# Opening radial layers released ahead of the node table, early constants, and other unread products between two edge stages

**Profile.** One profiled execution on the slowest core, in us unless ns is written; L12 is line 12 of the kernel. 1 busy time (PEld: TensorE's weight loads), 2 busy tenths in 40 slices (PEclk: granted clock), 3 DMA queues, 4 the chain that ended last, 5 costly groups with the idle time before them and its releaser, 6 DMA issues.

```text
span 1534.3 us, 39888 instructions
## 1 busy us (share of the span) xinstructions
PE 1282.5 (84%) x13438; PEld 750.4 (49%) x13438; DVE 945.4 (62%) x2528; ACT 568.8 (37%) x1858; POOL 956.0 (62%) x1004
## 2 busy tenths in 40 slices
PE   3578788878888887788888989898889889876999
PEld 1245555555455555554344444444444445433567
DVE  5555656553445554545567776776776776768783
ACT  3233433333333433332334544454445433233510
POOL 0677777777777777750777777777777777730000
PEclk9698998989899999989989999999999999997999
DMA  7332333333332333325333343334333334320001
GB/s 231 104 89 69 82 76 81 75 82 82 83 76 76 110 83 110 76 55 199 113 111 109 110 115 112 113 113 113 113 112 112 114 111 114 113 85 0 1 18 37
DMA packets 80157, 144.88 MB, mean 94 GB/s; under 512 B 25531, under 2 KB 34267, under 8 KB 79449
## 3 DMA queue, kind: packets, MB, share of 16 engines
q0 software_dynamic: 40000, 81.98, 20.2%
q1 hardware_dynamic: 39960, 60.38, 13.1%
HBM read 136.04 MB, written 6.24 MB: 93 GB/s over the span
## 4 chain that ended last, share of the span: by engine, by line
PE 42%; POOL 16%; issue 15%; DVE 14%; DMA 6%; ACT 4%; DVEq 2%; SPq 0%; POOLq 0%; PEldq 0%; ACTq 0%; PEld 0%
POOL ring L459 14%; PE ps L1115 6%; PE ps L1088 5%; PE ps L1101 5%; DMA ring<-mtab,src 4%; DVE arena L1591 4%; PE ps L877 4%; PE ps L1271 4%; PE ps L1262 4%; POOL arena L470 3%; PE ps L1137 2%; PE ps L893 2%; DVE arena L1589 2%; ACT wfT L662 2%; PE ps L1124 2%
## 5 line engine op out<-in xcount | busy, mean ns | idle before, releaser
L470 POOL DMA_INDIRECT arena<-utab,src x500 | 475.1, 950 | 208.2 <-issue 142.4
L459 POOL DMA_INDIRECT ring<-mtab,src x500 | 480.7, 961 | 196.5 <-issue 187.4
L1448 DVE TENSOR_TENSOR arena<-ps,ring 128x1024 f32<-128x1024 f32 x125 | 153.0, 1224 | 232.3 <-PE ps L877 225.3
L1591 DVE TENSOR_TENSOR arena<-ps,arena 128x768 f32<-128x768 f32 x250 | 226.4, 947 | 0.0
L650 ACT ACTIVATE arena<-ps 128x512 f32<-128x512 f32 x195 | 117.4, 602 | 265.7 <-PE ps L1088 258.3
L1101 PE MATMUL ps<-arena 64*128 64x256 f32 x1008 | 144.3, 405 | 72.6 <-DVE arena L1591 71.9
L1115 PE MATMUL ps<-arena 128*8 128x128 f32 (+1 forms) x4000 | 172.6, 317 | 0.0
L1101 PEld LDWEIGHTS ps<-arena 64*128 64x128 f32 x1008 | 88.1, 187 | 142.7 <-issue 101.3
L877 PE MATMUL ps<-arena,ring 128*64 128x128 f32 x2000 | 153.9, 302 | 0.0
L1115 PEld LDWEIGHTS ps<-arena 128*8 128x8 f32 x4000 | 100.4, 93 | 85.7 <-issue 59.0
L1589 DVE TENSOR_TENSOR arena<-ps,arena 128x512 f32<-128x512 f32 x125 | 86.4, 691 | 87.6 <-issue 45.8
(11 more groups left out here) (251 smaller groups left out, 1796.8 us busy)
## 6 DMA issues: line engine op xcount, KB each, us to landing
arena<-in_eaT SPq DMA_DIRECT2D x125, 256.0 KB
ring<-mtab,src POOLq DMA_INDIRECT x500
arena<-utab,src POOLq DMA_INDIRECT x500
arena<-in_rbf SPq DMA_DIRECT2D x132, 32.0 KB
utab<-arena SPq DMA_DIRECT2D x4, 512.0 KB, 3.8
ring<-in_fw SPq DMA_DIRECT2D x2, 1024.0 KB, 7.0
XT<-in_xT SPq DMA_DIRECT2D x2, 1000.0 KB
out<-XT SPq DMA_DIRECT2D x15, 128.0 KB, 1.7
```

Source lines behind the costliest of these rows:

```text
L459: pool.indirect_dma_start(MR[:, n % 4, k, 0:H], None, mtab, bass.IndirectOffsetOnAxis(ap=src[:, 4 * n + k:4 * n + k + 1], axis=0)).then_in ...
L470: pool.indirect_dma_start(G1[:, n % NSLOT, k, :], None, utab, bass.IndirectOffsetOnAxis(ap=src[:, 4 * n + k:4 * n + k + 1], axis=0)).then_ ...
L1448: dve.tensor_tensor(RM[:, n % 2, :, :, :], ps[:, 1, 0:P].rearrange("p (t q) -> p t q", t=4).unsqueeze(3).broadcast_to([P, 4, KH, WIN]), SW ...
L1591: return dve.tensor_tensor(q[:, :, 3 * part - 2:3 * part + 1, :], tp[:, :, part + 1:part + 2, :].broadcast_to([P, 4, 3, H]), x[:, :, 1:4, ...
```

**Timings so far.**

| | before |
|---|---|
| time, median of 3 (lowest to highest) | 1533.91 us (1530.84 to 1542.2) |
| time of the profiled execution | 1536.12 us |
| span of its trace | 1534.3 us |
| TensorE busy | 1282.5 us, 84% |
| GpSimd busy | 956.0 us, 62% |
| VectorE busy | 945.4 us, 62% |
| ScalarE busy | 568.8 us, 37% |
| mean granted TensorE clock | 0.93 |
| second stage's gathers (500) | 475.1 us busy, 950 ns each |

**Computes.**

```python
xn = _layernorm(x, axis=-1)                       # x: 2000 x 256, after the first layer
up0 = h0 @ W_up0                                  # h0, h1: the parts of xn
up1 = jnp.einsum('ncx,cd->ndx', h1, W_up1)
r = jax.nn.silu(edge_rbf @ M1)                    # 64000 x 16 -> 64000 x 64
r = jax.nn.silu(r @ M2)
r = jax.nn.silu(r @ M3)
tpw = (r @ M4).reshape(-1, 4, C)                  # 64000 x 256
x0 = up0[snd]
x1 = up1[snd]
m0e = tpw[:, 0] * x0 * sh0[:, None] + tpw[:, 3] * jnp.einsum('ecx,ex->ec', x1, sh1) * inv3
m1e = tpw[:, 1][:, :, None] * x0[:, :, None] * sh1[:, None, :] + tpw[:, 2][:, :, None] * x1 * sh0[:, None, None]
msg0 = jax.ops.segment_sum(m0e, rcv, num_segments=n)
msg1 = jax.ops.segment_sum(m1e, rcv, num_segments=n)
...
q, k, v = jnp.split(jnp.einsum('bnc,fc->bnf', x, Wqkv), 3, axis=-1)   # x: xn again
```

**Change tried.** The opening layers no longer wait for the table, the node columns and the accumulator; those waits stand before the first `weights` and after it. The request for the first radial inputs is released before the open chunk. The second stage's constants are loaded ahead of the node columns. The table's last store is issued by ScalarE instead of SP. Clearing `acc1` and the copy of `base` stand ahead of the open chunk, and the centring of `wkv1` lies inside it, after steps 8 and 17. The unread products are laid out anew: 6 of 256 columns instead of 5 at steps 4 and 13, one more at steps 0, 2, 9 and 18, and the 7 of 500 columns behind the chunk are gone.

```diff
@@ sync
             sp.wait_ge(S["s_xnd"], npass * (16 * CQ))
             sp.sem_inc(S["s_step"], 1)
+            for d_, n_ in ((wkv1.rearrange("p k c -> p (k c)"), "wkv1"), (wq1.rearrange("p k c -> p (k c)"), "wq1"),
+                           (woT.rearrange("p k c -> p (k c)"), "woT"),
+                           (m1, "m1"), (m2, "m2"), (m3, "m3"), (m4, "m4"), (mask64, "mask64")):
+                ld(d_, A[n_], "s_w1")
             for c in range(CQ):
                 sp.dma_start(YT[:, :, QN * c:QN * c + QN],
                              xnd[:, c * 2 * QN:(c + 1) * 2 * QN].rearrange("p (k n) -> p k n", k=2)
                              ).then_inc(S["s_yt"], 16)
-            for d_, n_ in ((wkv1.rearrange("p k c -> p (k c)"), "wkv1"), (wq1.rearrange("p k c -> p (k c)"), "wq1"),
-                           (woT.rearrange("p k c -> p (k c)"), "woT"),
-                           (m1, "m1"), (m2, "m2"), (m3, "m3"), (m4, "m4"), (mask64, "mask64")):
-                ld(d_, A[n_], "s_w1")
...
             sp.dma_start(shv.rearrange("p t k -> p (t k)"), A["sh"]).then_inc(S["s_yt"], 16)
-            store_up(npass * CQ, CQ)
-            sp.wait_ge(S["s_utab"], npass * (16 * CQ) + 16)
-            sp.sem_inc(S["s_step"], 1)
-            sp.wait_ge(S["s_yt"], UT)
             with sp.Fori(0, npass) as j:
                 sp.wait_ge(S["s_mlp"], j * MLPS + 9)
@@ scalar
+            act.wait_ge(S["s_moe"], npass * 8)
+            act.sem_inc(S["s_step"], 1)
+            act.memzero(acc1[:, 1:NA, :]).then_inc(S["s_acc1"], 1)
             for s in range(22):
                 chunk(npass * CQ, CQ, s)
+            act.wait_ge(S["s_upr"], npass * (2 * CQ) + 2)
+            act.sem_inc(S["s_step"], 1)
+            act.dma_start(utab[QN * CQ:NPAD, :].rearrange("(t p) h -> p t h", p=P),
+                          YC.rearrange("p (t d) -> p t d", d=D)).then_inc(S["s_utab"], 16)
...
-            act.memzero(acc1[:, 1:NA, :]).then_inc(S["s_acc1"], 1)
             act.sem_inc(S["s_ev"], 2)
@@ tensor
             spin(8)
             pe.wait_ge(S["s_base"], 1)
+            pe.sem_inc(S["s_mlp"], 9)
             for s in range(22):
                 chunk(npass * CQ, CQ, s)
                 if s in (4, 13):
-                    spin(5, 256)
-
-            spin(7)
+                    spin(6, 256)
+                if s in (0, 2, 9, 18):
+                    spin(1, 256)
+
             pe.wait_ge(S["s_w1"], 16 * NLOAD["s_w1"])
-            pe.wait_ge(S["s_wc"], 2)
-            pe.wait_ge(S["s_upr"], npass * (2 * CQ) + 2)
-            pe.wait_ge(S["s_utab"], npass * (16 * CQ) + 16)
-            pe.wait_ge(S["s_yt"], UT)
-            pe.wait_ge(S["s_acc1"], 2)
             pe.sem_inc(S["s_kvt1"], 1)
-            pe.sem_inc(S["s_mlp"], 9)
             pe.sem_inc(S["s_turn"], 1)
             pe.sem_inc(S["s_seg1"], 2)
...
                     layer(j, at, o, layer_)
                     spin(1, 256)
+                pe.wait_ge(S["s_acc1"], 2)
                 weights(j, 0, 0, 0)
+                pe.wait_ge(S["s_wc"], 2)
+                pe.wait_ge(S["s_upr"], npass * (2 * CQ) + 2)
+                pe.sem_inc(S["s_step"], 1)
+                pe.wait_ge(S["s_yt"], UT)
                 for o in range(NO):
@@ vector
             dve.drain().then_inc(S["s_base"], 1)
 
+            dve.memset(acc1[:, 0:1, :], 0.0)
+            link(dve.tensor_copy(base[:, :], LO[:, :]))
             for s in range(22):
                 chunk(npass * CQ, CQ, s)
-            dve.wait_ge(S["s_w1"], 16 * NLOAD["s_w1"])
-            for k in range(2):
-                centre(wkv1[:, k, :], 16, 64)
-            dve.sem_inc(S["s_wc"], 1)
-            link(dve.tensor_scalar(m4[:, 192:256], m4[:, 192:256], 3.0 ** -0.5, None, ALU.mult))
-            dve.memset(acc1[:, 0:1, :], 0.0).then_inc(S["s_acc1"], 1)
+                if s == 8:
+                    dve.wait_ge(S["s_w1"], 16 * NLOAD["s_w1"])
+                    centre(wkv1[:, 0, :], 16, 64)
+                    dve.tensor_scalar(m4[:, 192:256], m4[:, 192:256], 3.0 ** -0.5, None,
+                                      ALU.mult).then_inc(S["s_acc1"], 1)
+                if s == 17:
+                    centre(wkv1[:, 1, :], 16, 64)
+                    dve.sem_inc(S["s_wc"], 1)
             dve.wait_ge(S["s_acc1"], 2)
-            link(dve.tensor_copy(base[:, :], LO[:, :]))
-            dve.wait_ge(S["s_utab"], npass * (16 * CQ) + 16)
             dve.wait_ge(S["s_yt"], UT)
             dve.sem_inc(S["s_prod"], 3)
```

**Forecast.** GpSimd's back-to-back indirect gathers were taken to bound the second edge stage. Direct release 0.5, slot stop 1.0 and clock 1.4 sum to 2.9 us off the chain, for 1531 us, range 1526 to 1537.

**After the run.** Run time stayed within half a per cent, down by 0.34%.

| | before | after |
|---|---|---|
| time, median of 20 runs each, beside each other | 1536.07 us | 1529.53 us (1525.66 to 1534.96) |
| ratio, 95% interval | | 0.9966 (0.9953 to 0.9978) |
| time of the profiled execution | 1536.12 us | 1530.48 us |
| span of its trace | 1534.3 us | 1528.7 us |
| gathers of the second stage, busy | 475.1 us | 475.9 us |

The kernel became faster by 0.34%: 0.0034 x 1536 = 5.2 us, between 3.4 and 7.2. The busy sums of the engines do not show the gain (TensorE 1282.5 and 1285.1 us). It is found by following GpSimd's gathers.

The account below looks back on a forecast made before the run.

Parts of the forecast that it names:

- The gathers set the pace: Second edge stage: GpSimd's indirect gathers, one each 1.23 us, five hundred some 620 us, bound it, not the radial layers.
- the weights came near 734: Opening on TensorE: products end at 723.4, layers take about 10 us, so first weights near 734, some 6 us earlier.
- The unread products may hold the clock: Open chunk, step 11: eight products ran 6.42 us against 3.60 in the first stage; would give 2.8 us, 1.4 counted.
- One stop of 1.0 us goes: GpSimd before 745.15: three slots full before the first products had run, gathers stood 1.3 us; the 1.0 excess goes.
- The table's landing releases the gathers directly: Between table store and first gather: release no longer goes past VectorE's fill and copy, about 0.5 us.
- doing these two early gives nothing more: VectorE's clearing and copy, moved early, only fill waits of other engines and give no further gain.
- The way to the slower side: Open chunk: weights centred at step 8 land late, VectorE holds step 12, clock stays low, gathers start 3 us later: 1537 us.

**Why the prediction was right in its outcome and too small in its size.**

The main cause of the measured outcome, 0.9966 of the time before: the second edge stage ends when GpSimd's 500 back-to-back gathers end, and the change makes them start 3.75 us sooner after the open chunk's first product (30.09 against 33.84) and stop 1.79 us less (4.59 to 2.80 in the traces). Two parts of the change were needed for that, the new unread products in the chunk and the layers ahead of the table: with the old unread products put back into the changed kernel the time was 0.9988 of before, with the layers held until the table was there it was 1.0001. That the stops count is shown by the kernel before with nothing but a fourth slot for gathered rows: its gathers did not stop, took 626.49 us from first to last instead of 630.81, and it ran in 0.9958 of the time before (0.9940 to 0.9976).

1. The gathers set the pace, and an earlier opening on TensorE counts only as far as they start earlier or stop less: right. TensorE's first weights came 6.8 us earlier in the trace (733.73 against 740.54) and the time fell by 5.2. The pace was 1.25 us a gather, not the 1.23 read from a window of 100 us. That the weights came near 734, as forecast, is luck, as two misses cancelled: the chunk's products ended at 719.80 and not at 723.4, and the layers took 13.9 us and not 10, with a granted clock of 0.50 for the last 9.0 of them.

2. The unread products may hold the clock, worth 2.8 us, of which half was counted: the mechanism was right, the size wrong, and this is the term most off. In five traces of five with the new unread products TensorE's granted clock was 1.00 in the whole chunk, and the chunk took 25.84 to 25.92 us; in three of three with the old ones it fell and the chunk took 28.76 to 29.93. From before to after it went from 28.76 to 25.92, the whole 2.84 us.

3. One stop of 1.0 us goes, the one at the time when three slots were full before the first products had run: mis-sized. That stop, ahead of the thirteenth gather, was the first of six among the first 100 gathers, 2.72 us in all, and all six went. Later stops grew by 0.93, so 1.79 us were left.

4. The table's landing releases the gathers directly and not past VectorE's clearing of the accumulator and its copy of a base, for 0.5 us, and doing these two early gives nothing more: the path was right, the reason for the gain was not. In the kernel before VectorE worked off centring, clearing and copy from 719.70 to 728.17, and the first gather came 0.96 us after the copy's end. But the direct release is not what gained: with the copy and the wait for the table put back on VectorE behind the chunk, the changed kernel took 4.08 us from store to first gather (4.17 without), and its time was 0.9974 of before, not clear of the 0.9966 without. What gained the 0.91 us is that VectorE's list was done before the table was there; which of its parts had to move was not tried one by one.

5. The forecast added the terms as if each would pay by itself. They do not. With nothing but the new unread products in the kernel before, the chunk was 2.9 us shorter, yet the time was 1.0010 of before, as the gathers stopped for 8.59 us instead of 4.59. With the layers held until the table was there, and all else as changed, the gathers started as early and nothing was gained, with one stop of 7.65 us. In these two kernels the earlier gathers did not pay, as the products did not keep up; in the changed kernel the early layers see to that.

The sum of 0.5 + 1.0 + 1.4 = 2.9 us was low by the 1.4 in the clock, 0.8 in the stops and 0.4 in the release; the traces give 0.91 + 1.79 + 2.84 = 5.5 us. That the 1531 us lay near the 1529.53 measured is in part luck: it starts from 1533.91, and the kernel before took 1536.07 beside the changed one, from which 2.9 us less would be 1533.2. The chance of 0.94 for a change within 1% was well placed. The way to the slower side, weights centred late and step 12 held back, did not happen: in the changed kernel the first centring began at 704.70, and step 11 and the VectorE work of step 12 behind it lost nothing.

What stays open is why no gain of the new unread products alone was measured, even with four slots. With both, the time was 0.9979 of before, with four slots alone 0.9958. The chunk was 3.74 us shorter in the trace; VectorE's list took back 1.14 of that and stops 1.92, but twelve runs of each do not separate the two kernels. Open is also whether the held layers alone lost the gain, as the 7 unread products that stood ahead of the layers before were not put back with them.

**What to carry to other kernels.**

When one engine issues transfers back to back for a whole stage, write the time as its first start plus its stops, and price each part of a change in those two only. Count the slots before anything else: one more slot alone was worth about as much here (6.4 us, between 3.7 and 9.2) as the whole change (5.2, between 3.4 and 7.2). And look at what else has to end by the start: in the kernel before VectorE's late list of set-up work ended last, by 0.9 us, so work that fills other engines' waits can itself be on the path.

**What the runs showed of the hardware.**

The clock. In the kernel before, TensorE had been busy 3.75 of 5.41 us and then 4.46 of 6.49 us ahead of step 11, with no idle gap over 1.34 us between two products, and the granted clock fell (0.57 over step 11, where 1.00 is 2.4 GHz and 0.50 is 1.2). In the changed kernel it had been busy 5.02 of 5.42 and 5.08 of 6.29 us there, and the clock stayed at 1.00. In the two other kernels with the old unread products the clock fell earlier in the chunk, at step 2, whose products took 3.78 and 3.62 us instead of 1.98. The Trainium skill's page "TensorE: Matmul & The Clock Gate", section "Part 1: The HAM clock gate", also has just these two levels, set by how busy the array has been; the traces agree on the levels (0.50 and 1.00 in the windows above), and the busier stretch kept the higher one.

Behind the chunk, where the changed kernel leaves out the 7 products of 500 columns, it has the lower clock. TensorE was busy 1.77 of 4.17 us between the store and the first gather, and from there to the first weights the clock was 0.50. In the four kernels without these 7 products that last stretch ran at 0.50 to 0.58; in the four with them, where TensorE was busy all the time between store and first gather, at 0.85 to 1.00. In the changed kernel this cost the gathers nothing, as the thirteenth came after the usual 0.30 us. That the missing products are the reason is likely and not shown, as those four kernels also share the other moves of the change; the changed kernel with the 7 products kept was not run.

The gathers stopped at two fixed places. In every trace with three slots there is a stop ahead of the 114th and of the 330th gather, 0.14 to 1.84 us beyond the usual, that is not put down to VectorE's products. Timeline of GpSimd in the changed kernel:

```profile
865.15 1.00 POOL L466 DMA_INDIRECT arena<-utab,src  x1 [0.31 <-issue]
867.85 0.94 POOL L466 DMA_INDIRECT arena<-utab,src  x1 [1.69 <-issue]
...
1140.75 0.95 POOL L466 DMA_INDIRECT arena<-utab,src  x1 [1.70 <-issue]
```

With four slots alone there was none at either place; with four slots and the new unread products there was one of 0.95 at the 114th. What makes GpSimd wait there was not found.
